# Attention and mixture-of-experts kernel: other places for the shared expert's first-layer result, an earlier load of the last expert, and waits moved at the start and the end of the attention

## The chip, the cores and the metric

The kernel runs on one core of a Trainium2 chip. The metric is the device time of one execution in microseconds (us); three executions of the kernel before were timed, and one more was profiled. TensorE is PE below, VectorE is DVE, ScalarE is ACT, GpSimd is POOL and SyncE is SP; "SPq" is the queue of DMAs that SP issues.

## What is computed

The input is 4 batches of 512 tokens with 256 channels, and a context of 4 x 512 x 128. The reference, cut to what matters:

```
x = x + tanh(g_xattn) * attention(layernorm(x), ctx)      # causal self attention + cross attention, 16 heads of 16
h = layernorm(x)
gates = sigmoid(h @ Wg);  w = top-2 of 8 experts, scaled to sum 1
shared = (silu(h @ Ws1) * (h @ Ws3)) @ Ws2
routed = sum_e w[e] * (silu(h @ We1[e]) * (h @ We3[e])) @ We2[e]
out = x + tanh(g_ffn) * (shared + routed) / 3
```

All of it is float32 with 2,048 tokens, feed-forward width 512, one shared expert and 8 routed ones.

## The kernel before, in words

The program has four stages, and each engine has its own hand-written instruction stream; semaphores order them.

**Projections** (to about 112 us). For each batch 12 outputs are projected (`OUTPUTS`: 8 of queries and keys, which are split into three bfloat16 parts and sent through memory as stacks, and 4 of values). DVE writes the values into `V` and counts them in `value_ready` (16 in all); it counts the remainders of the splits in `split_rest` (32 in all).

**Attention** (about 112 to 484 us). It runs over 16 units (batch b, head group g), each in 8 steps v. In a step PE alternates between the scores by keys of this unit (`key_scores`, L1207, four heads; ACT exponentiates them, L550), the scores of the unit two ahead (`score_unit`, L1192 and L1195; DVE takes their maxima, L726, and PE may not run more than two of them ahead) and the product with the values of an earlier step (`times_values`, L1221). Ahead of the first step PE waits for all of `split_rest` and for all of `value_ready`. DVE writes the last two values (L697) at the very end of its projections. After the last product ACT copies the sums (`copy_o`, L565), PE transposes the copy (`o_to_rows`, L1235), DVE divides (`normalize`), POOL adds the two kinds of attention (`add_types`, L1006), and only then PE transposes the result (`y_to_columns`, L1250).

**Shared expert** (about 484 to 574 us). PE runs over 4 chunks c of 512 tokens and 4 pieces f of the width: `shared_up` (L1380) makes the two first-layer products of a piece (m = 0, then m = 1, into PSUM banks of their own), ACT takes the tanh, and DVE writes the hidden piece into `hTs[c % 2]` (L900). From chunk 1 on, each piece is followed by `shared_down` (L1389) of one tile of 128 tokens of the chunk before; four of them are left for the end. DVE adds x to each (`shared_out`, L908), and SP sends the tile out (L446). Here the rest of the last batch's attention, the router and the choice of slots lie between the pieces. From 522 to 563 us POOL scatters each token's row twice into `routed_rows` by 32 indirect DMAs (L1089, semaphores `scattered`).

**Routed experts** (from about 576 us). 39 tiles of 128 rows are read back (`xrow`, four buffers; L456 for the first four, L461 after), transposed (`rows_to_columns`, L1346), taken through the expert of the tile (`up` L1357, L1364, `down` L1371) and added to the output by POOL (L1101). The weights of the 8 experts and of the shared one lie in nine slots of the array `arena`. Ahead of the first `up` PE waits for all 8 experts (`expert_w_in`).

`hTs[0]`, which takes the hidden pieces of chunks 0 and 2, lies in the slot of expert 7 (`arena[:, (EXPERTS - 1) * w_words // NW ...]`). So that slot is free only when the products of chunk 2 are done. SP's order around this follows from it: experts 0 to 3 after the attention, 4, 5 and 6 behind output tiles 1, 3 and 5, expert 7 behind output tile 11, then output tile 12, then the wait for all scatters and the four reads of rows, then output tiles 13 to 15. `sp.wait_ge(yout_ready, YO0 + t + 1)` holds SP ahead of each output tile.

Of the kernel before, what the change touches and what calls it, by code (L numbers as in the profile page):

```python
# [26 lines left out]
ALU = mybir.AluOpType  # L27
# [3 lines left out]
P = 128  # L31
BATCH, SEQ, DM, DC = 4, 512, 256, 128
HEADS, HD = 16, 16
EXPERTS, FF, TOPK = 8, 512, 2
# [32 lines left out]
def build(nc, x, ctx_in, w_proj, w_cross, w_out, part_bias, row_params, Wg, Ws1, Ws3, Ws2, We1, We3, We2, out):  # L67
    with ExitStack() as ctx:
# [72 lines left out]
        def cut2(words):  # L141
# [39 lines left out]
        hTs = [words.rearrange("p (f t) -> p f t", f=FT) for words in (  # L181
            arena[:, (EXPERTS - 1) * w_words // NW:(EXPERTS - 1) * w_words // NW + FT * SEQ],
            arena2[:, 2 * 8 * G * 32:2 * 8 * G * 32 + FT * SEQ])]
# [47 lines left out]
        emap = rcut(RTILES).bitcast(I32)  # L231
        pad = sb("pad", [P, XW])
# [130 lines left out]
        def _(sp):  # L363
# [80 lines left out]
            for t in range(NTILE):  # L444
                sp.wait_ge(yout_ready, YO0 + t + 1)
                sp.dma_start(out_tiles[t], yout[:, t % 2]).then_inc(row_out[t % 2], 16)  # L446
                if t in (1, 3, 5):
                    load_expert(4 + t // 2)
                if t == 3 * QT - 1:

                    load_expert(EXPERTS - 1)
                if t == 3 * QT:
                    for h in range(HALVES):
                        sp.wait_ge(scattered[h], 16 * 2 * NTILE // HALVES)
                    for r in range(4):
                        sp.dma_start(xrow[:, r], ro[r]).then_inc(row_in[r], 16)  # L456
# [210 lines left out]
        def _(dve):  # L667
# [225 lines left out]
            def shared_hidden(c, f):  # L893
# [6 lines left out]
                dve.tensor_tensor(hTs[c % 2][:, f], gated[:, i % 2], ps[:, 3 + i % 2], ALU.mult).then_inc(sh_hid, 1)  # L900

            def shared_out(t):
                dve.wait_ge(sh_down, t + 1)
                if t == 0:
                    dve.wait_ge(xr_kept, BATCH - 1)
# [210 lines left out]
        def _(pe):  # L1116
# [81 lines left out]
            def key_scores(b, g, v, h):  # L1198

                y, j, q0 = key_tile(v)  # L1200
                bank, ring = b_bank(b, g, h)
                if (g, v) == (2, 0):
                    ring = 2
                    if bank == A_BANK:
                        pe.wait_ge(a_maxed, AMAX0 + 16 * G * BATCH)
# [4 lines left out]
            def times_values(b, g, v):  # L1210
                y, j, q0 = key_tile(v)
                u = G * b + g
                if v == 0:
                    pe.wait_ge(v_staged, u + 1)
                if j == 0:
# [115 lines left out]
            pe.wait_ge(value_ready, NVALUE * BATCH)  # L1331
# [7 lines left out]
            o_to_rows(G * BATCH - 1, 0, job(BATCH, "prev", "y"))  # L1339
# [34 lines left out]
            def shared_up(c, f):  # L1374
# [3 lines left out]
                for m in range(2):  # L1378
                    for k in range(KT):
# [4 lines left out]
            def shared_down(t):  # L1384
# [3 lines left out]
                for f in range(FT):  # L1388
                    mm = pe.matmul(ps[:, 5 + t % 2, 0:DM], hTs[c % 2][:, f, P * tok:P * tok + P], w2[:, EXPERTS, f],  # L1389
# [108 lines left out]
```

## Time and profile before

| | |
|---|---|
| Three runs | 823.30, 825.69 (median) and 829.02 us |
| Profiled execution | 824.11 us, of which the span of the core is 822.4 us |
| Granted TensorE clock, mean over the span | 0.991 of full speed |
| PE busy | 773.2 us, 94% of the span |
| DVE, ACT, POOL busy | 436.8, 394.0 and 236.4 us |
| DMA | 80.06 MB, mean 97 GB/s |
| Chain of work that ended last, by engine | PE 80%, DVE 7%, ACT 5%, issue 4%, DMA 2% |

The page divides the span into 40 slices of about 20.6 us. PE's busy digit is 8 or 9 in all but slice 0 and the last, and the granted clock's digit is 9 in all but slice 28 (576 to 596 us), where it is 8, and the last one, where it is 7. So the place to look for time is the small number of moments at which PE stands.

### The profile page before, as it was taken

To read this page: it belongs to the slowest core of one execution; us is meant where nothing else is said; L and a number is where in the kernel's file an instruction comes from. 1 tells how busy PE (TensorE), PEld (TensorE's weight loads), DVE (VectorE), ACT (ScalarE), POOL (GpSimd) and SP (SyncE) were. 2 spreads that over 40 slices of the span, in tenths; PEclk is the share of its full clock that TensorE was granted. 3 is DMA by queue.
4 is the path that set the end of the run, shared out by engine and by line. 5 is a ranking of instruction groups with operands and counts; after the bars stand their busy time and mean duration, and the time that the engine had idled before them with its cause. 6 is when DMAs were issued, how large, how long until landed. Compare 5 with 4: busy or idle time off the path is not lost.

```text
span 822.4 us, 12282 instructions
## 1 busy us (share of the span) xinstructions
PE 773.2 (94%) x4012; PEld 395.1 (48%) x4013; DVE 436.8 (53%) x653; ACT 394.0 (48%) x815; POOL 236.4 (29%) x277
## 2 busy tenths in 40 slices
PE   3998989999999999999999989998999999999993
PEld 1554533333443435343343446555656566656562
DVE  1669897777788676777866126632222222222220
ACT  1443257767767776777767951110232333333331
POOL 2785441211122121221113120473032323232322
PEclk9999999999999999999999999999899999999997
DMA  8486663433432234343220044584123232323221
GB/s 235 150 233 189 161 193 92 98 98 98 105 85 63 68 82 105 99 99 85 65 55 2 9 140 168 167 281 165 35 45 45 45 45 45 45 45 46 44 45 19
DMA packets 58031, 80.06 MB, mean 97 GB/s; under 512 B 8192, under 2 KB 44800, under 8 KB 57984
## 3 DMA queue, kind: packets, MB, share of 16 engines
q1 hardware_dynamic: 49408, 68.13, 29.9%
q0 software_dynamic: 7152, 9.34, 7.0%
q10 hardware_dynamic: 1424, 1.98, 1.0%
q8 instruction: 27, 0.44, 0.2%
q14 instruction: 20, 0.16, 0.1%
HBM read 49.86 MB, written 29.56 MB: 97 GB/s over the span
## 4 chain that ended last, share of the span: by engine, by line
PE 80%; DVE 7%; ACT 5%; issue 4%; DMA 2%; POOL 1%; SPq 0%; DVEq 0%; ACTq 0%; POOLq 0%
PE ps L1357 16%; PE ps L1221 12%; PE ps L1207 12%; PE ps L1371 8%; PE ps L1192 7%; PE ps L1380 7%; DVE maxes L726 4%; PE ps L1167 4%; ACT arena L550 3%; PE ps L1389 3%; PE ps L1364 2%; PE ps L1259 2%; PE ps L1235 1%; PE ps L1346 1%; PE ps L1195 1%
## 5 line engine op out<-in xcount | busy, mean ns | idle before, releaser
L550 ACT ACTIVATE arena<-ps 128x512 f32<-128x512 f32 (+3 forms) x512 | 252.1, 520 | 97.3 <-PE ps L1207 90.6
L726 DVE TENSOR_REDUCE maxes<-ps 128x2 f32<-128x1024 f32 (+3 forms) x256 | 255.1, 1022 | 73.6 <-PE ps L1195 59.2
L1207 PE MATMUL ps<-arena 98*128 98x512 bf16 (+3 forms) x512 | 168.8, 344 | 10.1 <-ACT arena L550 3.8
L1357 PE MATMUL ps<-arena 128*128 x312 | 147.5, 596 | 0.0
L1192 PE MATMUL ps<-arena 96*128 96x512 bf16 (+3 forms) x512 | 139.3, 340 | 3.9 <-DVE maxes L726 3.2
L1207 PEld LDWEIGHTS ps<-arena 98*128 98x128 bf16 x512 | 48.3, 97 | 153.8 <-ACT arena L550 129.5
L1221 PE MATMUL ps<-arena 128*32 128x512 f32 (+3 forms) x1024 | 115.9, 524 | 2.6 <-issue 1.2
L1101 POOL DMA_INDIRECT out<-arena x39 | 60.6, 1553 | 190.3 <-ACT arena L642 187.2
L887 DVE SCALAR_TENSOR_TENSOR arena<-arena,ps 128x512 f32<-128x512 f32 x39 | 26.8, 688 | 139.1 <-ACT arena L631 139.1
L1047 POOL TENSOR_SCALAR_AFFINE_SELECT arena<-arena 128x512 f32<-128x512 f32 x64 | 40.6, 635 | 156.2 <-ACT arena L550 156.2
L1357 PEld LDWEIGHTS ps<-arena 128*128 128x128 f32 x312 | 55.8, 191 | 41.9 <-issue 40.4
L1371 PE MATMUL ps<-arena 128*128 x312 | 73.9, 380 | 0.8 <-ACT arena L636 0.8
L1192 PEld LDWEIGHTS ps<-arena 96*128 96x128 bf16 x512 | 48.5, 98 | 37.4 <-DVE maxes L726 14.6
L1371 PEld LDWEIGHTS ps<-arena 128*128 128x128 f32 x312 | 56.3, 190 | 7.5 <-issue 1.5
L1380 PE MATMUL ps<-arena 128*128 128x512 f32 x128 | 57.4, 593 | 0.0
L1195 PE MATMUL ps<-causal_b,ident_b 128*128 128x128 bf16 x256 | 51.2, 219 | 0.0
L519 ACT ACTIVATE arena<-ps,bias 128x512 bf16<-128x512 f32 x32 | 22.0, 688 | 59.6 <-PE ps L1167 57.4
L1006 POOL TENSOR_TENSOR arena<-arena 128x256 f32<-128x256 f32 x16 | 11.6, 727 | 135.0 <-DVE arena L745 135.0
L1167 PE MATMUL ps<-arena 128*128 128x512 f32 x96 | 46.5, 618 | 2.5 <-DVE arena L707 0.9
L631 ACT ACTIVATE arena<-ps 128x512 f32<-128x512 f32 x39 | 23.3, 597 | 52.0 <-PE ps L1357 52.0
L626 ACT COPY arena<-ps 128x256 f32<-128x256 f32 x39 | 14.5, 372 | 66.3 <-PE ps L1346 66.3
L988 POOL TENSOR_TENSOR arena<-arena 128x512 bf16<-128x512 f32 x32 | 36.9, 1155 | 31.8 <-ACT arena L501 30.5
(139 smaller groups left out, 735.7 us busy)
## 6 DMA issues: line engine op xcount, KB each, us to landing
stacks<-arena SPq DMA_DIRECT2D x32, 384.0 KB, 2.6
arena<-stacks SPq DMA_DIRECT2D x64, 192.0 KB, 3.6
arena<-in_We SPq DMA_DIRECT2D x24, 512.0 KB, 8.5
arena<-stacks SPq DMA_DIRECT2D x64, 128.0 KB, 3.5
arena<-routed_rows SPq DMA_DIRECT2D x39, 129.0 KB, 2.1
arena<-stacks SPq DMA_DIRECT2D x64, 64.0 KB, 3.7
routed_rows<-pad SPq DMA_DIRECT2D x9, 387.0 KB, 4.6
xall<-in_x SPq DMA_DIRECT2D x4, 512.0 KB, 8.9
```

Of the source, the lines that this page charges most:

```text
L550: act.activation(prob[:, v % 4, h, q0:SEQ], ps[:, b_bank(b, g, h)[0], q0:SEQ], ACT.Exp, scale=SCALE).then_inc(exp_done, 1)
L726: dve.tensor_reduce(maxes[:, r, y, 2 * pair:2 * pair + 2, qt], ps[:, slot:slot + 2, 0:keys], AX, ALU.max).then_inc(a_maxed, 1)
L1047: pool.affine_select(out=diag, in_=diag, compare_op=ALU.is_ge, fill=0.0, base=0, pattern=[[0, G], [1, P]], channel_multiplier=-1).then_inc ...
L1101: pool.indirect_dma_start(out=out[:, :], out_offset=bass.IndirectOffsetOnAxis(ap=xrow[:, r, DM:DM + 1].bitcast(mybir.dt.uint32), axis=0), ...
L1167: mm = pe.matmul(bank, wproj[:, t, k, P * half:P * half + P], xnT[:, k], start=k == 0, stop=k == KT - 1)
L1192: mm = pe.matmul(ps[:, slot + s, 0:keys], stk[0:ROWS, g, 2 * y, h, P * qt:P * qt + P], stk[0:ROWS, g, 2 * y + 1, h, 0:keys], start=True, s ...
L1195: mm = pe.matmul(ps[:, slot + s, keys - P:keys], ident_b[:], causal_b[:], start=False, stop=True)
L1207: pe.matmul(ps[:, bank, q0:SEQ], stk[0:STACKED, g, 2 * y + 1, h, P * j:P * j + P], stk[0:STACKED, g, 2 * y, h, q0:SEQ], start=True, stop=T ...
L1221: mm = pe.matmul(ps[32 * h:32 * h + 32, O_BANK, q0:SEQ], vaug[:, g % 2, v, h], prob[:, v % 4, h, q0:SEQ], start=j == 0, stop=j == QT - 1)
L1357: mm = pe.matmul(ps[:, 1 + 2 * m + r % 2], xT[:, r % 2, k], w13[:, e, m, k], start=k == 0, stop=k == KT - 1)
L1371: mm = pe.matmul(ps[:, DOWN_BANK, 0:DM], hT[:, r % 2, f], w2[:, e, f], start=f == 0, stop=f == FT - 1)
L1380: mm = pe.matmul(ps[:, 1 + 2 * m + i % 2], w13[:, EXPERTS, m, k, P * f:P * f + P], xTs[c][:, k], start=k == 0, stop=k == KT - 1)
```

## The change

The change does four things.

1. The hidden pieces of chunks 0 and 2 no longer lie in expert 7's slot. `hTs[0]` becomes a list of four places: two in `spare` (words of `V` behind the rows and the routing's arrays), one where `xstage` begins, and one behind `hTs[1]`. For these, DVE waits ahead of its first hidden piece for `v_staged` (all values of the attention staged) and for `xr_kept` (the staged rows of batch 2 copied away); a wait for the latter ahead of its first `shared_out` goes.
2. SP loads expert 7 behind output tile 7 instead of tile 11.
3. SP waits for the scatters and asks for the first four tiles of rows behind output tile 11, ahead of tile 12, instead of behind tile 12.
4. PE's wait for all 16 `value_ready` ahead of the attention becomes a wait for 15 ahead of the second head's scores and one for 16 ahead of the first product with values. At the end of the attention the transposes `o_to_rows` move from in front of the shared expert's first piece to between its m = 0 and m = 1 products.

```diff
-        hTs = [words.rearrange("p (f t) -> p f t", f=FT) for words in (
-            arena[:, (EXPERTS - 1) * w_words // NW:(EXPERTS - 1) * w_words // NW + FT * SEQ],
-            arena2[:, 2 * 8 * G * 32:2 * 8 * G * 32 + FT * SEQ])]
...
+        spare = rcut(2 * SEQ)
+        odd_at = 2 * 8 * G * 32
+        columns_at = odd_at + FT * SEQ
...
+        hTs = [[spare[:, 0:SEQ], spare[:, SEQ:2 * SEQ], arena2[:, stage_at:stage_at + SEQ],
+                arena2[:, columns_at:columns_at + SEQ]],
+               [arena2[:, odd_at + SEQ * f:odd_at + SEQ * (f + 1)] for f in range(FT)]]
...
-                if t in (1, 3, 5):
+                if t in (1, 3, 5, 7):
                     load_expert(4 + t // 2)
                 if t == 3 * QT - 1:
 
-                    load_expert(EXPERTS - 1)
-                if t == 3 * QT:
                     for h in range(HALVES):
                         sp.wait_ge(scattered[h], 16 * 2 * NTILE // HALVES)
...
+                if i == 0:
+                    dve.wait_ge(v_staged, G * BATCH)
+                    dve.wait_ge(xr_kept, BATCH - 1)
...
-                if t == 0:
-                    dve.wait_ge(xr_kept, BATCH - 1)
...
+                if (b, g, v, h) == (0, 0, 0, 1):
+
+                    pe.wait_ge(value_ready, NVALUE * BATCH - 1)
...
+                    if u == 0:
+                        pe.wait_ge(value_ready, NVALUE * BATCH)
...
-            pe.wait_ge(value_ready, NVALUE * BATCH)
...
-            o_to_rows(G * BATCH - 1, 0, job(BATCH, "prev", "y"))
...
+                    if m and i == 0:
+                        o_to_rows(G * BATCH - 1, 0, job(BATCH, "prev", "y"))
```

On SP, from output tile 6 to the end of the shared expert, the kernel before issues this (L437 to L439 are the three weight arrays of one expert, `routed_rows` the rows read back):

```order
L446 DMA out<-arena 128x256 [waits yout_ready] x6
L437 DMA arena<-in_We 128x2x512
L438 DMA arena<-in_We 128x2x512
L439 DMA arena<-in_We 128x4x256
L446 DMA out<-arena 128x256 [waits yout_ready]
L456 DMA arena<-routed_rows 128x258 [waits scattered1,scattered0]
L456 DMA arena<-routed_rows 128x258 x3
L446 DMA out<-arena 128x256 [waits yout_ready] x3
```

The changed kernel issues this in the same stretch:

```order
L453 DMA out<-arena 128x256 [waits yout_ready] x2
L444 DMA arena<-in_We 128x2x512
L445 DMA arena<-in_We 128x2x512
L446 DMA arena<-in_We 128x4x256
L453 DMA out<-arena 128x256 [waits yout_ready] x4
L461 DMA arena<-routed_rows 128x258 [waits scattered1,scattered0]
L461 DMA arena<-routed_rows 128x258 x3
L453 DMA out<-arena 128x256 [waits yout_ready] x4
```

The three weight DMAs moved ahead of four output tiles, and the four reads of rows ahead of one; between the scatters' wait and the reads nothing else stands now.

On PE, at the end of the attention, the kernel before has this (L1221 the last product with values, L1235 the transposes of the copied sums, L1380 the shared expert's first piece, L1250 `y_to_columns`):

```order
L1221 MATMUL ps<-arena 32x128 [waits masked,exp_done]
L1221 MATMUL ps<-arena 32x128 x3
L1235 MATMUL ps<-ident,arena 128x128 [waits misc_free,o_copied]
L1235 MATMUL ps<-ident,arena 128x128 x3
L1380 MATMUL ps<-arena 128x512 [waits shared_w_in]
L1380 MATMUL ps<-arena 128x512 x3
L1250 MATMUL ps<-ident,arena 128x128 [waits misc_free,y_added]
```

The changed kernel has the following there:

```order
L1232 MATMUL ps<-arena 32x128 [waits masked,exp_done]
L1232 MATMUL ps<-arena 32x128 x3
L1391 MATMUL ps<-arena 128x512 [waits shared_w_in]
L1391 MATMUL ps<-arena 128x512
L1246 MATMUL ps<-ident,arena 128x128 [waits misc_free,o_copied]
L1246 MATMUL ps<-ident,arena 128x128 x3
L1391 MATMUL ps<-arena 128x512 x2
L1261 MATMUL ps<-ident,arena 128x128 [waits misc_free,y_added]
```

Two of the four products of the first piece now stand between the last product with values and the transposes; the other two still stand ahead of `y_to_columns`. (A float32 matmul of this listing is two records of the trace.)

## Rows read from the trace of the kernel before

**Rows 1.** The waits of PE: releaser, us in total, times, longest us.
```profile
PE ps L1127 <- DVE arena L678: 11.1, 1, 11.1
PE ps L1346 <- DMA arena<-routed_rows: 3.9, 1, 3.9
```

**Rows 2.** Timeline of PE, shared to routed experts: start, duration, line, count, idle before.
```profile
565.42 7.07 PE L1389 MATMUL ps<-arena 128*128 128x256 f32 x32
576.43 0.69 PE L1346 MATMUL ps<-ident,arena 128*128 128x128 f32 x2 [3.94 <-DMA arena<-routed_rows]
576.91 3.62 PE L1389 MATMUL ps<-arena 128*128 128x256 f32 x8
...
580.75 5.68 PE L1357 MATMUL ps<-arena 128*128 x12
586.27 0.60 PE L1364 MATMUL ps<-ident,arena 128*128 128x128 f32 x4
586.71 1.88 PE L1357 MATMUL ps<-arena 128*128 x4
588.43 0.38 PE L1346 MATMUL ps<-ident,arena 128*128 128x128 f32 x2
588.65 1.89 PE L1371 MATMUL ps<-arena 128*128 x8
590.38 1.88 PE L1357 MATMUL ps<-arena 128*128 x4
```

**Rows 3.** Busy time by stretch: PE, PEld, DVE, ACT, POOL, clock, DMA share, GB/s.
```profile
549.00:565.00 16.00, 16.00 (x51) 9.31 (x50) 6.04 (x10) 1.81 (x4) 10.82 (x13) 1.00 0.36 128
565.00:568.00 3.00, 3.00 (x14) 2.46 (x13) 1.40 (x3) 0.00 (x0) 0.00 (x0) 1.00 0.00 0
575.00:581.00 6.00, 4.57 (x13) 3.75 (x14) 0.91 (x2) 0.38 (x2) 0.00 (x0) 0.50 0.34 116
```

**Rows 4.** Timeline of SP's DMA issues, end of the shared expert: start, duration.
```profile
543.19 25.01 SPq L446 DMA_DIRECT2D out<-arena  x6
568.24 0.44 SPq L437 DMA_DIRECT2D arena<-in_We  x1
...
570.38 2.05 SPq L456 DMA_DIRECT2D arena<-routed_rows  x4
```

**Rows 5.** The page's DMA issues: count, KB each, median us from issue to landing.
```profile
arena<-routed_rows SPq DMA_DIRECT2D x39, 129.0 KB, 2.1
```

**Rows 6.** The 32 scatters of line 1089: first and last start, landing.
```profile
L1089 POOL DMA_INDIRECT routed_rows<-V x32: 956/960/1243, 522.1 to 562.2; - x32
...
DMA to landing us min/median/max: 2.5/4.5/7.9
```

**Rows 7.** Timeline of all engines, end of the attention.
```profile
482.72 0.42 PE L1221 MATMUL ps<-arena 128*32 128x128 f32 x8 [0.75 <-POOL arena L1047]
...
483.84 0.66 PE L1235 MATMUL ps<-ident,arena 128*128 128x128 f32 x4 [0.70 <-ACT arena L565]
...
484.33 3.60 PE L1380 MATMUL ps<-arena 128*128 128x512 f32 x8
...
485.33 0.72 POOL L1006 TENSOR_TENSOR arena<-arena 128x256 f32<-128x256 f32 x1 [2.76 <-DVE arena L745]
...
487.77 1.04 PE L1250 MATMUL ps<-ident,arena 128*128 128x128 f32 x8
```

**Rows 8.** Timeline of all engines, start of the attention.
```profile
112.36 0.74 DVE L707 SCALAR_TENSOR_TENSOR arena<-ps,bias,arena 128x512 f32<-128x512 f32 x1
113.02 1.28 DVE L697 TENSOR_TENSOR V<-ps,row_sb 128x512 f32<-128x512 f32 x2
...
114.50 0.38 PE L1207 MATMUL ps<-arena 98*128 98x512 bf16 x1 [2.42 <-issue]
...
115.35 4.63 DVE L726 TENSOR_REDUCE maxes<-ps 128x2 f32<-128x1024 f32 x4
...
119.16 0.60 PE L1192 MATMUL ps<-arena 96*128 96x512 bf16 x2
```

More of the change, by code:

```diff
@@ L231, in build @@
         emap = rcut(RTILES).bitcast(I32)
+        spare = rcut(2 * SEQ)
+        odd_at = 2 * 8 * G * 32
+        columns_at = odd_at + FT * SEQ
+        assert columns_at + SEQ <= kept_at - 2 * QT * G - KT * SEQ
+        assert stage_at + SEQ <= s2_words - 2 * DM
+        hTs = [[spare[:, 0:SEQ], spare[:, SEQ:2 * SEQ], arena2[:, stage_at:stage_at + SEQ],
+                arena2[:, columns_at:columns_at + SEQ]],
+               [arena2[:, odd_at + SEQ * f:odd_at + SEQ * (f + 1)] for f in range(FT)]]
         pad = sb("pad", [P, XW])
@@ L899, in shared_hidden @@
                 dve.wait_ge(sh_up, 2 * i + 2)
-                dve.tensor_tensor(hTs[c % 2][:, f], gated[:, i % 2], ps[:, 3 + i % 2], ALU.mult).then_inc(sh_hid, 1)
+                if i == 0:
+                    dve.wait_ge(v_staged, G * BATCH)
+                    dve.wait_ge(xr_kept, BATCH - 1)
+                dve.tensor_tensor(hTs[c % 2][f], gated[:, i % 2], ps[:, 3 + i % 2], ALU.mult).then_inc(sh_hid, 1)
             def shared_out(t):
                 dve.wait_ge(sh_down, t + 1)
-                if t == 0:
-                    dve.wait_ge(xr_kept, BATCH - 1)
                 if t >= 2:
@@ L1388, in shared_down @@
                 for f in range(FT):
-                    mm = pe.matmul(ps[:, 5 + t % 2, 0:DM], hTs[c % 2][:, f, P * tok:P * tok + P], w2[:, EXPERTS, f],
+                    mm = pe.matmul(ps[:, 5 + t % 2, 0:DM], hTs[c % 2][f][:, P * tok:P * tok + P], w2[:, EXPERTS, f],
                                    start=f == 0, stop=f == FT - 1)
```

## Prediction

> **What bounds the kernel now.** I read the page first. PE is busy over the whole span and is most of the chain that ended last; DVE and ACT have room. So the kernel is as long as PE's work plus the moments in which PE stands or runs slowly. The second view is the list of PE's waits [rows 1]: almost nothing in it is long. One wait of 11.1 us lies at the start of the projections, which the change does not touch. The next is 3.9 us for the first rows of the routed experts; ahead of the first scores of the attention it stands 2.42 us [rows 8]. The third view is the timeline at these two places and at the end of the attention [rows 2, 7, 8], and the fourth is the table by stretch, which has the granted clock [rows 3]. The reader is to see one costly place, the hand-over from the shared to the routed experts, and two cheap ones.
>
> **The hand-over.** PE ends a run of 32 records of L1389 that began at 565.42. A run of 8 such records takes 1.73 us from start to start at full clock, by the 8 of L1371 of the same shape (588.65 to 590.38) [rows 2]. So 32 take 6.88 us with 0.215 us each, and PE is free at 572.30. It is to transpose the first rows, and starts at 576.43, 4.13 us later. The releaser is the read of `routed_rows` [rows 1, 2]. Why it is late is in SP's queue: the reads were issued from 570.38 on, behind expert 7's three loads, issued from 568.24 on [rows 4]. The first read took 576.43 - 570.38 = 6.05 us to arrive, where the median of all 39 is 2.1 us [rows 5]. It stood behind 1.5 MB of weights.
>
> The stand has a second price. From 575 to 581 us the granted clock is 0.50, the lower of the two levels (1.2 of 2.4 GHz) [rows 3]. PE's path from the transposes to `up` at 580.75 took 580.75 - 576.43 = 4.32 us. At full clock it is two transposes (588.65 - 588.43 = 0.22 us), 8 records of L1389 (1.73 us) and two transposes (0.22 us), 2.17 us. So 2.15 us are clock. The 12 records of L1357 after it took 586.27 - 580.75 = 5.52 us where three runs of four take 3 x 1.72 = 5.16 us (586.71 to 588.43) [rows 2]: 0.36 us more. In all the hand-over costs 4.13 + 2.15 + 0.36 = **6.64 us** over a PE that never stands.
>
> The page "TensorE: Matmul & The Clock Gate" of the Trainium skill, in its section "What's actually happening", says that a gate halves the array's clock when PE has been idle, and gives it back after work. By that rule the slow stretch goes with the stand, the term is 6.64 us as worked out, and the trace agrees in so far as the 0.50 directly follows the stand. If the slow clock had another cause and stayed, the term would be the 4.13 us alone.
>
> What does the change make of it? Expert 7 goes behind output tile 7. Tiles 6 to 11 are issued between 543.19 and 568.20, the first and last of six about 5 us apart, so tile 7 is at about 547.5 and the load is issued from about 548 on. From 549 to 565 the DMA engines are busy only 0.36 of the time [rows 3], so 5 to 6 us of loading fit in those 16 us, and PE needs expert 7 only at 574. The rows are asked for right behind tile 11, at about 568.25, if the scatters have landed. The last scatter starts at 562.2 [rows 6], and from 565 to 568 the DMA share is 0.00 [rows 3], so they all have: this wait costs nothing. With 2.1 us for the read [rows 5] the first rows arrive at 570.4; if the four reads share the engines and the first takes 3 us, at 571.3. PE wants them at 572.30. The margin is 1.0 to 1.9 us, and the **6.64 us go**.
>
> What is behind the moved reads in SP's queue: output tile 12 goes out up to 2.05 us later, the issue of four reads [rows 4], at about 570.3 instead of 569.8, but no longer behind weights. DVE may write tile 14 only when tile 12 has left. That is at about 573, and tile 15 is then done at about 575. PE asks for it after the first `up`, 3.4 us after 574.5. It stays hidden by some 3 us.
>
> **The end of the attention.** PE's last product with values starts at 482.72 and takes 0.42 us; PE then stands 0.70 us for ACT's copy, and transposes from 483.84. `shared_up` begins at 484.33 and its 8 records end at 487.77 [rows 7]. After the change the m = 0 half (1.72 us) begins at 483.14, the transposes at 484.86, m = 1 at 485.35 (they take 484.33 - 483.84 = 0.49 us), and it ends at 487.07: **0.70 us** earlier. But the transposes are 1.02 us later, and on them hang DVE's division and POOL's addition. That addition ended at 485.33 + 0.72 = 486.05, 2.21 us after the transposes began, and would now end at 487.07, just when PE asks. So this edge has no cover left. The bounds are 0 (the chain through DVE and POOL slips by another 0.7 us) and the 0.70.
>
> **The start of the attention.** PE stands 2.42 us ahead of 114.50, until DVE has written both last values (113.02 + 1.28) [rows 8]. Now it begins with the last of `split_rest`, which DVE gives at 112.36 + 0.74 = 113.10, so at 113.2 with the signal, 1.3 us earlier: the upper bound. But DVE's own stream does not move. Its first maximum still begins at 115.35, each takes 4.63 / 4 = 1.16 us, and PE may run only two `score_unit`s ahead. So the fifth one, at 119.16, must wait for the third maximum, which ends at 115.35 + 3 x 1.16 = 118.83. With signals that is 118.87, 0.29 us earlier. I take **0.3 us**, with 0 and 1.3 as bounds; I hold to the low side because this DVE row names the limit.
>
> **What costs nothing.** The hidden pieces are written by the same instruction with the same shape. DVE's two new waits ahead of the first piece are for things long done: the last staging feeds the unit whose last product starts at 482.72 [rows 7], and the third copy of rows stands ahead of that unit's masks in POOL's stream. If they were not, `y_to_columns` and the pieces behind it would be late one for one.
>
> **The sum.** 6.64 + 0.70 + 0.3 = **7.6 us**. Against its own execution of 824.11 us (822.4 us of span and 1.7 us around it) this gives 816.5. That execution is below the median of the three runs, 825.69; from there it would be 818.1. The median of the four is 824.9, and I forecast 824.9 - 7.6 = **817.3 us**. All stages behind a gain are PE's own stream with waits that follow it, so they shift as a whole.
>
> **The rivals.**
> (a) *The rows come late all the same, by a little.* Expert 7's load now lies amid the scatters. Landings of scatters ranged to 7.9 us [rows 6]; if the last needs that, it lands at 562.2 + 7.9 = 570.1, and the rows at 572.2 to 573.1. That is at most 0.8 us of stand and hardly any slow clock, and if the load holds up more of them, 1 to 3 us. For it: both go over the same engines. Against it: the load should be over by 555. Gain 4.5 to 6.8 us, time 818 to 820.5.
> The page "DMA: Bandwidth & Descriptors" of the Trainium skill says, in its section "Back-pressure in remote DMA" and for transfers between cores, that stalled writes stall the other queues of the same DMA engine too. Here that would work for (a), as the scatters are another queue than SP's; no row shows it.
> (b) *The stand has another cause and stays*: the change does not do what it says, for instance because the read itself is slow after scatters or the weights come late. Then only the 1.0 us of the two ends are left, 823.9. Against it: all 39 reads have a median of 2.1 us.
> (c) *It becomes slower.* One mechanism: SP waits for the scatters ahead of tile 12, and POOL is held up by the load. Rows would arrive 2.1 us after the last landing; they arrived at 576.43, and the two ends give 1.0 us. So it turns to a loss when the last scatter lands later than 576.43 + 1.0 - 2.1 = 575.3, 13 us after its start. Longest seen is 7.9 us. At 17 us it would be 4 us of loss, 829.
> (d) *The start gives its whole 1.3 us* instead of 0.3: 816.3.
>
> **How the numbers follow.** Forecast 0.68, (a) 0.14, (b) 0.07, (c) 0.03, (d) 0.08. A change of under 1% (8.3 us, below 817.4 or above 833.9) is about what a measurement of this kernel can't tell from none. The runs before differ by 5.7 us among themselves, so a median of a few has an uncertainty of about 1.5 us either way. The forecast stands on the limit: of its 0.68 a little over half counts as faster, of (d) three quarters, of the others nearly nothing. That gives faster 0.46, same 0.51, slower 0.03. The range from 814.5 (the whole sum from the lower executions with (d)) to 821.5 (case (a)) leaves out (b) and (c) and the edges of the noise.
>
> **What the profile would show.** The 3.9 us wait for `routed_rows` is gone from PE's waits, the clock between the last `shared_down` and the first `up` is 1.00, and the first `up` begins about 7 to 7.5 us earlier (near 573.5). The reads of rows are issued near 567.2 and land in 2 to 3 us. The first transposes of y begin near 486.7, and the fifth `score_unit` near 118.87. It is wrong if the wait or the 0.50 is still there, if a new wait ahead of `up` for weights or for tile 15 has taken its place, or if PE's new waits in the attention eat the 0.3 us.

## The result, and the profile after

| | before | after |
|---|---|---|
| Runs taken for the comparison | 823.76 us median of 6 (820.95 to 829.02) | 817.01 us median of 6 (816.4 to 817.9) |
| Ratio, with its 95% interval | | 0.9911 (0.9890 to 0.9932) |
| Span of the profiled execution | 822.4 us | 814.8 us |
| The same kernel once more, on another occasion | 824.95 us median of 19 (821.37 to 826.72) | 820.13 us median of 7 (816.1 to 821.29), ratio 0.9939 (0.9915 to 0.9962) |

The kernel became 0.9% faster in the first comparison and 0.6% in the second. The two profiled executions differ by 822.4 - 814.8 = 7.6 us of span. The medians differ by 6.75 us in the first comparison and by 4.82 us in the second. Why the second gives less is taken up further down; the cause is narrowed there, not shown.

The list of PE's waits after the change, to be read against [rows 1] (releaser, us in total, times, longest us):

```profile
PE ps L1133 <- DVE arena L683: 10.8, 1, 10.8
...
PE ps L1198 <- DVE maxes L731: 3.8, 9, 0.8
...
PE ps L1216 <- issue: 1.1, 1, 1.1
```

The wait for `routed_rows` is gone. The wait ahead of the first scores, 2.42 us in [rows 8], is 1.1 us. The list before also had 3.2 us of waits for maxima (L1198 now, L1192 then), of which there are 3.8 now; that is the new limit at the start.

The hand-over, which answers to [rows 2] (timeline of PE: start, duration, line, count, and the idle time before where there is any):

```profile
565.11 6.21 PE L1400 MATMUL ps<-arena 128*128 128x256 f32 x28
571.15 0.38 PE L1355 MATMUL ps<-ident,arena 128*128 128x128 f32 x2
571.37 1.89 PE L1400 MATMUL ps<-arena 128*128 128x256 f32 x8
573.10 0.38 PE L1355 MATMUL ps<-ident,arena 128*128 128x128 f32 x2
573.32 5.37 PE L1366 MATMUL ps<-arena 128*128 x12
578.53 0.60 PE L1373 MATMUL ps<-ident,arena 128*128 128x128 f32 x4
```

No row ends with an idle time, so PE did not stand. One number will serve for all experiments on this place: **the hand-over**, from the moment PE is free of the long run of `shared_down` to the first transposes of hidden rows (L1364 before, L1373 here). Before it was 586.27 - 572.30 = 13.97 us, now it is 578.53 - 571.15 = 7.38 us.

SP's issues in the same stretch, which answer to [rows 4]:

```profile
546.44 0.43 SPq L444 DMA_DIRECT2D arena<-in_We  x1
...
551.21 15.81 SPq L453 DMA_DIRECT2D out<-arena  x4
567.12 1.82 SPq L461 DMA_DIRECT2D arena<-routed_rows  x4
568.99 5.16 SPq L453 DMA_DIRECT2D out<-arena  x4
```

Expert 7 is asked for at 546.4 and the rows at 567.12. In the profile of the changed kernel these four reads took 2.2 to 2.7 us to land. With 2.2 us for the first, which I take to be the shortest, its rows were there at 569.3, 1.8 us ahead of PE. The page's row of granted clock shows that the slice at 0.8 is gone; only the last one is lower:

```profile
PEclk9999999999999999999999999999999999999997
```

The end of the attention, which answers to [rows 7]:

```profile
482.14 0.42 PE L1232 MATMUL ps<-arena 128*32 128x128 f32 x8 [0.75 <-POOL arena L1053]
482.49 1.98 PE L1391 MATMUL ps<-arena 128*128 128x512 f32 x4
...
484.31 0.60 PE L1246 MATMUL ps<-ident,arena 128*128 128x128 f32 x4
...
485.75 0.73 POOL L1012 TENSOR_TENSOR arena<-arena 128x256 f32<-128x256 f32 x1 [3.76 <-DVE arena L750]
...
486.54 1.09 PE L1261 MATMUL ps<-ident,arena 128*128 128x128 f32 x8
```

From the last product with values to `y_to_columns` it is 486.54 - 482.14 = 4.40 us, where it was 487.77 - 482.72 = 5.05 us.

The start of the attention, which answers to [rows 8] (L811 is DVE's product `tbp`, L994 a subtraction of POOL, L1000 POOL's memset of the values' buffer):

```profile
110.01 1.94 PE L1184 MATMUL ps<-arena 128*128 128x256 f32 x8
...
113.07 0.38 PE L1216 MATMUL ps<-arena 98*128 98x512 bf16 x1 [1.11 <-issue]
...
113.76 1.15 POOL L994 TENSOR_TENSOR arena<-arena 128x512 bf16<-128x512 f32 x1 [1.80 <-ACT arena L506]
114.08 0.98 DVE L811 TENSOR_SCALAR tbp<-row_sb,tanh_g 128x256 f32<-128x256 f32 x1
...
114.86 1.95 POOL L1000 MEMSET arena<- 128x2048 f32 x1
...
115.05 4.60 DVE L731 TENSOR_REDUCE maxes<-ps 128x2 f32<-128x1024 f32 x4
...
116.32 0.60 PE L1198 MATMUL ps<-arena 96*128 96x512 bf16 x2 [0.58 <-DVE maxes L731]
...
118.58 0.61 PE L1198 MATMUL ps<-arena 96*128 96x512 bf16 x2
```

As one execution starts its attention a little earlier or later than another, I count here from the start of the last value projection (L1184, in the kernel before L1178 at 110.15). The fifth `score_unit` came 119.16 - 110.15 = 9.01 us after it before, and 118.58 - 110.01 = 8.57 us after it now.

### The profile page after: what moved, and what is told of

It reads as the page before. It is cut to its first block, busy times and chain, and to the rows that moved or that the text cites. A ratio compares the mean times of both kernels' runs of the same rounds, so it can differ in the third digit from the quotient of the medians.

```text
span 814.8 us, 12284 instructions
## 1 busy us (share of the span) xinstructions
PE 771.0 (95%) x4012; PEld 393.4 (48%) x4013; DVE 436.7 (54%) x653; ACT 393.9 (48%) x815; POOL 236.9 (29%) x277
## 4 chain that ended last, share of the span: by engine, by line
PE 79%; DVE 8%; ACT 4%; issue 4%; POOL 2%; DMA 2%; POOLq 0%; DVEq 0%; ACTq 0%
PE ps L1366 17%; PE ps L1232 12%; PE ps L1216 12%; PE ps L1380 8%; PE ps L1198 7%; PE ps L1391 7%; DVE maxes L731 5%; PE ps L1400 3%; ACT arena L555 3%; PE ps L1173 3%; PE ps L1373 2%; PE ps L1270 2%; PE ps L1246 1%; PE ps L1201 1%; PE ps L1355 1%
## 5 line engine op out<-in xcount | busy, mean ns | idle before, releaser
L1198 PE MATMUL ps<-arena 96*128 96x512 bf16 (+3 forms) x512 | 139.3, 340 | 4.7 <-DVE maxes L731 3.8
L1380 PE MATMUL ps<-arena 128*128 x312 | 73.9, 380 | 0.8 <-ACT arena L641 0.8
L1198 PEld LDWEIGHTS ps<-arena 96*128 96x128 bf16 x512 | 48.3, 98 | 38.8 <-DVE maxes L731 16.4
L1380 PEld LDWEIGHTS ps<-arena 128*128 128x128 f32 x312 | 56.3, 190 | 7.5 <-issue 1.5
L994 POOL TENSOR_TENSOR arena<-arena 128x512 bf16<-128x512 f32 x32 | 36.9, 1156 | 31.7 <-ACT arena L506 30.4
L647 ACT ACTIVATE arena<-ps,arena 128x256 f32<-128x256 f32 x39 | 18.5, 474 | 52.5 <-PE ps L1380 52.5
```

Source lines behind the costliest of these rows:

```text
L1198: mm = pe.matmul(ps[:, slot + s, 0:keys], stk[0:ROWS, g, 2 * y, h, P * qt:P * qt + P], stk[0:ROWS, g, 2 * y + 1, h, 0:keys], start=True, s ...
L1380: mm = pe.matmul(ps[:, DOWN_BANK, 0:DM], hT[:, r % 2, f], w2[:, e, f], start=f == 0, stop=f == FT - 1)
```

## The experiments

All twelve runs, in the order in which they ran. "Hand-over" is the number defined above; a dash says that it isn't given, as nothing there was changed. The runs fall into three occasions, and each ratio is to the kernel before on the same occasion: its median was 824.14 us (25 times) beside the first four runs, 824.95 us (19) beside after_again to best_load_late, and 825.90 us (7) beside the last four. So times of one occasion can be compared directly, and across occasions the ratios.

| run | median us (range, runs) | ratio to before (interval) | span of its profile | hand-over |
|---|---|---|---|---|
| places | 824.25 (820.20 to 828.16, 10) | 0.9994 (0.9971 to 1.0016) | 822.6 | 14.45 |
| swap | 825.97 (823.85 to 827.92, 10) | 1.0012 (0.9996 to 1.0027) | 824.6 | 13.11 |
| rows_late | 817.37 (816.57 to 820.17, 4) | 0.9912 (0.9882 to 0.9941) | 815.9 | 7.38 |
| load_late | 826.16 (822.69 to 830.05, 10) | 1.0018 (0.9998 to 1.0038) | 825.1 | 10.76 |
| after_again | 820.13 (816.10 to 821.29, 7) | 0.9939 (0.9915 to 0.9962) | 815.1 | - |
| best | 816.00 (815.46 to 816.87, 6) | 0.9903 (0.9885 to 0.9921) | 814.1 | 7.38 |
| no_start | 819.04 (816.94 to 820.55, 5) | 0.9936 (0.9914 to 0.9957) | 816.0 | - |
| best_load_late | 821.37 (820.51 to 822.87, 10) | 0.9960 (0.9946 to 0.9975) | 821.0 | 13.44 |
| best_no_start | 818.68 (818.36 to 819.55, 4) | 0.9912 (0.9884 to 0.9940) | 816.6 | 7.38 |
| b_no_end | 816.67 (one run) | | 814.9 | - |
| b_end_later | 817.73 (one run) | | 816.0 | - |
| b_load_10 | 815.65 (one run) | | 813.9 | 7.38 |

### places: only the new places

```diff
# on the kernel before: hTs as a list of the four new places, DVE's waits with it
+                if i == 0:
+                    dve.wait_ge(v_staged, G * BATCH)
+                    dve.wait_ge(xr_kept, BATCH - 1)
+                dve.tensor_tensor(hTs[c % 2][f], gated[:, i % 2], ps[:, 3 + i % 2], ALU.mult).then_inc(sh_hid, 1)
```

> The kernel before with one edit: the hidden pieces of chunks 0 and 2 in the four new places, with DVE's waits that belong to them. Expert 7 is still loaded behind output tile 11, the rows are still asked for behind tile 12, and the waits at both ends of the attention are as before. Theory (the places only permit the earlier load): the same time as before within 0.3 us in the profile, with PE's stand for routed_rows of 3.9 us and the clock of 0.50 still there. Rival (the places themselves cost or give something, for instance through slower DVE writes into V or the two new waits): DVE's product into the new places would take another time than 0.69 us, or PE would be off by 0.5 us and more between 484 and 565 us.

The time is that of before. DVE's product is 0.69 us in either place, and PE's first `project_out` stood at 492.14 where it was 492.08. The stand was 4.74 us here instead of 3.94. So no cost or gain of the places themselves shows; they are the permission for what follows.

### rows_late: the rows asked for behind tile 12 again

```diff
-                if t == 3 * QT - 1:
+                if t == 3 * QT:
```

> The changed kernel with one part undone: the four tiles of rows are asked for behind output tile 12 again; expert 7 stays behind tile 7. Theory (the weights ahead of the rows were the cost, the place of the request behind tile 11 or 12 is worth little): the request goes out at about 568.9 instead of 567.1, the first rows arrive at 571.2 to 571.6 where PE wants them at 571.15, so PE stands 0 to 0.5 us, the clock stays at 1.00, and the time is at most 0.5 us over the changed kernel. Rival (the earlier request carries part of the gain): 1.8 us later, one for one.

The timeline of PE:

```profile
566.46 6.21 PE L1400 MATMUL ps<-arena 128*128 128x256 f32 x28
572.50 0.38 PE L1355 MATMUL ps<-ident,arena 128*128 128x128 f32 x2
...
579.88 0.60 PE L1373 MATMUL ps<-ident,arena 128*128 128x128 f32 x4
```

The hand-over is 579.88 - 572.50 = 7.38 us, as in the changed kernel to the hundredth, with no idle time. By this run the earlier request is worth nothing on its own: 1.8 us of margin cover the tile between, but only just. The request went out at 570.19, and with 2.2 us for the first read its rows were there at 572.39, 0.1 us ahead of PE.

### load_late: expert 7 behind tile 11 again

```diff
-                if t in (1, 3, 5, 7):
+                if t in (1, 3, 5):
                     load_expert(4 + t // 2)
                 if t == 3 * QT - 1:
 
+                    load_expert(EXPERTS - 1)
```

> The changed kernel with the other part undone: expert 7 is loaded behind output tile 11 again, ahead of the request for rows, which also stays behind tile 11. Theory: the request goes out at about 568.7 and its first read takes the 6 us of the kernel before, so rows arrive near 574.7; PE stands 3.5 us from 571.15, and slow clock follows that costs about 2 us. The time is 5 to 6 us over the changed kernel. Rival (the rows' request one tile earlier gives the gain): under 2 us over the changed kernel.

```profile
581.44 0.44 PE L1356 MATMUL ps<-ident,arena 128*128 128x128 f32 x2 [3.11 <-DMA arena<-routed_rows]
```

The stand is back, for the rows. The hand-over is 588.90 - 578.14 = 10.76 us, 3.38 us over the changed kernel and not 5 to 6, since the clock granted between 578 and 586 us stayed at 1.00 in this execution. But the whole was 9 us slower, and its profile is 7 us late long before the hand-over. That was not expected. Against the profile of the changed kernel it is 1.0 us late at the last value projection (111.05 for 110.01), 5.6 us at POOL's first addition into `xall` (152.25 for 146.64) and 7.0 us at its last (441.15 for 434.14). The 4.6 us in between lie at the start of the attention, which the part on after_again and best takes up. The last 1.4 us come with a granted clock of 0.93 and 0.64 between 276 and 284 us, and why it fell there stays open.

### swap: on the kernel before, the rows first and expert 7 behind them

```diff
                 if t == 3 * QT - 1:
 
-                    load_expert(EXPERTS - 1)
-                if t == 3 * QT:
                     for h in range(HALVES):
...
                         sp.dma_start(xrow[:, r], ro[r]).then_inc(row_in[r], 16)
+                    load_expert(EXPERTS - 1)
```

> The kernel before with one edit on SP alone: behind output tile 11 it asks for the first four tiles of rows first and loads expert 7 behind them. The hidden pieces stay in expert 7's slot. Theory (what costs is the order in the queue, but the weights need their own 6 us): the rows arrive in time at about 570.5, and PE now stands for expert 7 ahead of the first up, from 574.5 until about 576.5 to 577.5, so 2 to 3 us of stand with at most 1 us of slow clock. Gain 3 to 4.5 us over before. Rival A (only the rows' place in the queue mattered): gain of the whole 6.6 us. Rival B (weights behind the rows are as bad): gain under 1.5 us.

The timeline of PE, and one row of the table by stretch (PE, PEld, DVE, ACT, POOL, clock, DMA share, GB/s):

```profile
575.31 0.38 PE L1345 MATMUL ps<-ident,arena 128*128 128x128 f32 x2
...
581.47 7.11 PE L1356 MATMUL ps<-arena 128*128 x12 [3.83 <-issue]
588.42 0.60 PE L1363 MATMUL ps<-ident,arena 128*128 128x128 f32 x4
```

```profile
583.00:584.00 1.00, 1.00 (x2) 0.34 (x1) 0.00 (x0) 0.00 (x0) 0.00 (x0) 0.50 0.03 8
```

The rows are in time, at 575.31 PE goes straight on. Then it stands 3.83 us ahead of the first `up`, which waits for expert 7, and the clock falls behind that stand as it did before. The 12 records of L1356 take 588.42 - 581.47 = 6.95 us instead of 5.16. The hand-over is 13.11 us against 13.97: 0.86 us won where I expected 3 to 4.5. I had put the landing of the weights at 576.5 to 577.5 and the clock at 1 us; from PE's free moment that is 4.2 to 5.2 us, and it was 6.1 us here, with 1.8 us of clock behind it. The gain is that of my rival B (under 1.5 us), reached by the stand that the theory named. With the load behind tile 11, both orders in the queue make PE wait, for the rows or for the weights. The load has to be earlier, and that needs the new places.

### best_load_late: load_late without the disturbance at the start

The kernel is best (below) with load_late's edit.

> The kernel best with expert 7 loaded behind output tile 11 again, ahead of the request for rows: load_late once more, but with DVE's constants out of the way, so that the start can't blur it. Theory (the weights ahead of the rows cost a stand and, most times, slow clock): 3.4 us over best where the clock stays at 1.00 as in the profile of load_late, 5 to 6 us where it falls. Rival (loading late costs nothing once the request for rows comes behind tile 11): under 1 us over best.

```profile
575.72 0.44 PE L1356 MATMUL ps<-ident,arena 128*128 128x128 f32 x2 [4.22 <-DMA arena<-routed_rows]
576.00 2.97 PE L1401 MATMUL ps<-arena 128*128 128x256 f32 x8
...
584.78 0.60 PE L1374 MATMUL ps<-ident,arena 128*128 128x128 f32 x4
```

```profile
577.00:578.00 1.00, 1.00 (x4) 0.77 (x3) 0.48 (x1) 0.00 (x0) 0.00 (x0) 0.50 0.01 2
```

PE was free at 571.34 (28 records from 565.30 on), so the hand-over is 584.78 - 571.34 = 13.44 us. That is 6.06 us over best, and the median is 821.37 - 816.00 = 5.4 us over it. This is the hand-over's price with all else equal: 575.72 - 571.34 = 4.38 us in which PE does nothing (4.22 us by the row) and about 1.7 us of slow clock.

### b_load_10: expert 7 behind tile 10

```diff
-                if t in (1, 3, 5, 7):
-                    load_expert(4 + t // 2)
+                if t in (1, 3, 5, 10):
+                    load_expert(min(4 + t // 2, EXPERTS - 1))
```

> The kernel best with expert 7 loaded behind output tile 10 instead of tile 7: issued about 5 us ahead of the request for rows, where the scatters are nearly over. Theory (what counts is that the 1.5 MB are through when the rows are asked for): the load takes 5 to 6 us, the rows come 0 to 1.5 us late by their normal 2.3 us of landing, PE stands 0 to 0.5 us, the clock stays at 1.00. Rival (any weights in the queue shortly before cost the whole 6 us): the stand and the clock of best_load_late.

```profile
561.24 0.43 SPq L444 DMA_DIRECT2D arena<-in_We  x1
...
566.48 1.82 SPq L461 DMA_DIRECT2D arena<-routed_rows  x4
```

Asked for 5.2 us ahead of the rows, the weights disturb nothing: the hand-over is 577.87 - 570.49 = 7.38 us. Behind tile 11, 1.6 us ahead of the rows, they cost 6 us. So by this one run the load could stand three tiles later than the change puts it.

### after_again and best: the collision at the start

In swap and load_late the attention began badly. The rows of DVE's `tbp` and of POOL's memset in swap, and those of load_late with PE's wait behind them:

```profile
114.74 2.73 DVE L805 TENSOR_SCALAR tbp<-row_sb,tanh_g 128x256 f32<-128x256 f32 x1
...
115.51 1.81 POOL L993 MEMSET arena<- 128x2048 f32 x1
```

```profile
115.12 2.73 DVE L812 TENSOR_SCALAR tbp<-row_sb,tanh_g 128x256 f32<-128x256 f32 x1
...
115.89 1.81 POOL L1001 MEMSET arena<- 128x2048 f32 x1
...
119.09 1.03 PE L1199 MATMUL ps<-arena 96*128 96x512 bf16 x2 [2.33 <-DVE maxes L732]
```

`tbp` takes 2.73 us here and ends at 117.47 (swap), 0.15 us behind the memset's end at 117.32. In the changed kernel it took 0.98 us and ended at 115.06, 0.15 us behind the end of POOL's subtraction at 114.91. Up to there swap has the program of the kernel before, where `tbp` took 0.99 us, and load_late that of the changed one. To test it, DVE's two constants were moved; that kernel is best, and after_again is the changed kernel itself, once more beside it:

```diff
-            dve.wait_ge(tanh_ready, 1)
-            dve.tensor_scalar(tbp[:], rowb[:, 2], tanh_g[:, 0:1], None, ALU.mult).then_inc(tbp_ready, 1)
-
-            dve.tensor_scalar(ffn_c[:], tanh_g[:, 1:2], 0.5 / (1 + TOPK), None, ALU.mult).then_inc(ffn_c_ready, 1)
...
                             unit_max(G * b + g + 2, g % 2, 2 * v + 1)
+                        if first and (g, v) == (0, 5):
+                            dve.wait_ge(tanh_ready, 1)
+                            dve.tensor_scalar(tbp[:], rowb[:, 2], tanh_g[:, 0:1], None, ALU.mult).then_inc(tbp_ready, 1)
+                            dve.tensor_scalar(ffn_c[:], tanh_g[:, 1:2], 0.5 / (1 + TOPK), None,
+                                              ALU.mult).then_inc(ffn_c_ready, 1)
```

> The changed kernel itself, once more, on the chip of the three runs beside it. In the profiles so far the same instruction of DVE, the product tbp at the start of the attention, took 0.98 us (before, changed, places, rows_late) or 2.73 us (swap, load_late) while a memset of POOL ran beside it, and where it took 2.73 us PE stood or ran at a clock of 0.50 behind it. Theory (it is chance which of the two happens, and it is no part of the change): the times of the changed kernel lie near 817 us with some of 820 us and above. Rival (the changed kernel is always near 817): no time over 819 us.

> The changed kernel with one more edit on DVE: the two constants tbp and ffn_c are computed behind the maxima of step 5 of the first unit, instead of ahead of the first maximum. Theory (DVE's stream limits the start of the attention, and the collision with POOL's memset lies in it): the first maximum begins 1.1 us earlier, at about 114.0 in the clock of the changed kernel's profile, PE's waits for maxima of 0.58 us and the like behind it go, and the fifth score_unit comes 0.4 to 0.8 us earlier. The median is 0.5 us below the changed kernel's where that has no collision, and there are no times above 819 us. Rival (the start is limited by ACT's exponentials or by the scores): under 0.2 us. Rival (the constants just move the wait, since POOL needs tbp in the second unit): no gain.

```profile
110.26 1.94 PE L1184 MATMUL ps<-arena 128*128 128x256 f32 x8
...
114.33 4.61 DVE L731 TENSOR_REDUCE maxes<-ps 128x2 f32<-128x1024 f32 x4
...
118.04 0.60 PE L1198 MATMUL ps<-arena 96*128 96x512 bf16 x2
```

```profile
115.11 1.80 POOL L1000 MEMSET arena<- 128x2048 f32 x1
...
130.04 0.34 DVE L792 TENSOR_SCALAR tbp<-row_sb,tanh_g 128x256 f32<-128x256 f32 x1
```

With no POOL work beside it `tbp` takes 0.34 us. So 0.98 is, by these times, already a collision (with POOL's subtraction that ran from 113.76 to 114.91), and 2.73 is one with the memset too. The memset shows who came first: it took 1.95 or 1.96 us in the five profiles where `tbp` took 0.98 or 0.99 us, and 1.80 or 1.81 us both in the three with 2.73 us and in the six where `tbp` was moved away. So in the first case the memset seems to have given way to `tbp` by 0.15 us, and in the second `tbp` to the memset. The fifth `score_unit` comes 118.04 - 110.26 = 7.78 us after the last value projection, 0.79 us earlier than in the changed kernel, and the wait of 0.58 us for a maximum is gone.

The changed kernel's seven times fall into two groups, 816.1, 816.8, 817.1 and 820.1, 820.5, 820.7, 821.3. best has six times from 815.46 to 816.87 and none above. That fits the expectation, but so few times don't show that best removes the upper group: the first comparison of the changed kernel had six times from 816.4 to 817.9 and none above either. That the upper group is the collision is not shown. Its profile was taken in the lower group (`tbp` 0.98 us), and the three profiles with 2.73 us (swap, load_late, no_start) are of other kernels. What was measured in every execution is the mean granted clock: 0.991 for all four of the upper group, 0.994 or 0.995 for the lower one. I estimate from this that 0.004 x 818 = 3.3 us of the 3 to 5 us between the groups are slow clock.

The collision and the slow clock are two things. In no_start `tbp` took 2.73 us and the clock stayed up: the first transposes of maxima came 119.61 - 109.77 = 9.84 us after the last value projection instead of 118.73 - 110.15 = 8.58, so 1.3 us later. In swap they came 121.74 - 110.67 = 11.07 us after it, 2.5 us later, and the clock had fallen before the collision could reach PE (timeline of PE, and one row of the table by stretch):

```profile
115.02 0.58 PE L1206 MATMUL ps<-arena 98*128 98x512 bf16 x1 [2.41 <-issue]
```

```profile
115.00:116.00 1.00, 0.98 (x3) 0.42 (x4) 1.00 (x1) 0.30 (x1) 1.00 (x2) 0.50 0.00 0
```

Here the 0.50 begins at the end of PE's stand for the values, which the kernel before has too (2.42 us), and PE then never stands for a maximum. In load_late it was the other way about: the clock was at 1.00 until 119 us, PE stood 2.33 us for a maximum that the collision had held back, and the 0.50 began with the end of that stand. So a collision can bring the slow clock with it, but the slow clock also comes without one, and the upper group may be either.

### no_start and best_no_start: one wait for all values again

```diff
+            pe.wait_ge(value_ready, NVALUE * BATCH)
             pe.wait_ge(ones_rows, 2 * G)
```

(with the two finer waits taken out).

> The changed kernel with the part at the start of the attention undone: PE waits for all 16 value_ready ahead of the first scores again. Theory: the stand ahead of the first scores is 2.4 us again, and the fifth score_unit comes 0.43 us later than in the changed kernel, counted from the start of the last value projection, so the kernel is 0.4 us longer without a collision. Rival (the finer wait frees the whole 1.3 us of the stand): 1.3 us longer.

This run says nothing on the edit: its profile has the collision, and its five times are spread from 816.94 to 820.55 us.

> The kernel best with the part at the start of the attention undone (PE waits for all 16 value_ready ahead of the first scores). Here DVE's constants no longer stand ahead of its first maximum, so neither the collision nor DVE's stream covers the stand. Theory (in the changed kernel DVE's stream held the gain of the finer wait to 0.43 us): counted from the start of the last value projection, the fifth score_unit comes 0.8 to 1.2 us later than in best (8.6 to 9.0 us instead of 7.8). Rival (the finer wait is worth 0.4 us whatever DVE does): 0.4 us later.

```profile
110.20 1.94 PE L1184 MATMUL ps<-arena 128*128 128x256 f32 x8
...
114.56 0.38 PE L1213 MATMUL ps<-arena 98*128 98x512 bf16 x1 [2.41 <-issue]
...
119.21 0.60 PE L1198 MATMUL ps<-arena 96*128 96x512 bf16 x2
```

119.21 - 110.20 = 9.01 us against 7.78 in best: here the finer wait is worth 1.23 us, nearly all of the 1.3 us by which it shortens the stand, where in the changed kernel it was worth 0.44. So DVE's stream held the rest. The two kernels ran on different occasions, and their ratios to the kernel before, 0.9912 (0.9884 to 0.9940) and 0.9903 (0.9885 to 0.9921), are the same within their intervals; so the 1.23 us are shown by the profiles alone. The spans of the two profiles differ by 2.5 us. The rest is one more piece, a granted clock of 0.79 between 272 and 280 us, in the middle of the attention, which costs 1.4 us by POOL's additions into `xall`, as in load_late; what caused it, and whether it belongs to the edit, stays open.

### b_no_end and b_end_later: the place of the transposes

```diff
# on best: in both, o_to_rows leaves its place between m = 0 and m = 1
-                    if m and i == 0:
-                        o_to_rows(G * BATCH - 1, 0, job(BATCH, "prev", "y"))
...
# b_no_end: behind the last product with values
             times_values(BATCH - 1, G - 1, 7)
+            o_to_rows(G * BATCH - 1, 0, job(BATCH, "prev", "y"))
...
# b_end_later: behind both products of the first piece
                     shared_up(c, f)
                     if (c, f) == (0, 0):
+                        o_to_rows(G * BATCH - 1, 0, job(BATCH, "prev", "y"))
```

> The kernel best with the transposes o_to_rows back in front of the shared expert's first piece. Theory: from the start of the last product with values to the start of y_to_columns the changed kernel takes 4.40 us (482.14 to 486.54) and the kernel before 5.05 us (482.72 to 487.77), so here 5.05 us, 0.65 us more, with a stand of 0.7 us for ACT's copy. Rival (the gain at the end came with another part of the change): 4.4 us.

> The kernel best with the transposes o_to_rows one half piece later still, behind both products m = 0 and m = 1 of the first piece. Theory (the place between the halves is the latest that costs nothing, since DVE's division and POOL's addition hang on it): the addition ends 1.7 us later, about 2.2 us after the transposes, and PE stands about 1.7 us ahead of y_to_columns, which comes 1.6 to 1.8 us later than in best. Rival (there is cover left): PE does not stand.

The end of the attention in b_no_end, and in b_end_later:

```profile
481.78 0.43 PE L1232 MATMUL ps<-arena 128*32 128x128 f32 x8 [0.75 <-POOL arena L1053]
...
486.83 1.04 PE L1261 MATMUL ps<-ident,arena 128*128 128x128 f32 x8
```

```profile
481.96 0.43 PE L1232 MATMUL ps<-arena 128*32 128x128 f32 x8 [0.75 <-POOL arena L1053]
...
488.08 1.09 PE L1261 MATMUL ps<-ident,arena 128*128 128x128 f32 x8 [1.62 <-POOL arena L1012]
```

b_no_end takes 5.05 us, that of the kernel before. b_end_later takes 6.12 us, 1.72 us more than the 4.40 of the changed kernel, and PE stands for POOL's addition. The place between the two halves wins 0.65 us, and the one later place that was run loses that and 1.07 us more.

## Why the prediction came out as it did, point by point

- **The bound and the cheap places.** PE's stream was the kernel, and its stands were the thing to price. The spans differ by 7.6 us, the sum of the forecast was 7.6 us, and the time forecast was 817.3 us for 817.01 measured. The agreement of the time owes something to luck: the baseline of 824.9 us was a median of four executions, later medians were 823.76 to 825.9, and the medians moved by 6.75 us and, the second time, by 4.82 us, not by 7.6. The bounds of 817.4 and 833.9 us in the prediction count from another baseline, 825.69 us, than the forecast does.
- **The hand-over, forecast 6.64 us.** Measured 13.97 - 7.38 = 6.59 us. The parts are as forecast: no stand, no slow clock. The 0.05 us between them are in the 12 records of `up`, which took 578.53 - 573.32 = 5.21 us at full clock, where I had taken 5.16. The arrival that I gave, 570.4 to 571.3, is in the time of the kernel before; PE is 1.15 us earlier here, so it is 569.3 to 570.2, and 569.3 was measured. That tile 12 goes out later stayed hidden, as forecast.
- **What makes it.** I counted both of SP's edits in one term. The runs split it: undoing expert 7's earlier load alone brings back 6.06 of the 6.59 us (best_load_late), undoing the earlier request alone brings back nothing (rows_late, 0.00 us), and the new places alone give nothing (places). How much the late load costs differs from profile to profile: 3.38 us where the clock stays up (load_late), and 7.07 us in places, which has the queue's order of the kernel before, where it was 6.59.
- **The end, forecast 0.70 us.** Measured 0.65 us. That no cover is left was right: behind both halves, the transposes cost 1.72 us.
- **The start, forecast 0.3 us.** Measured 0.44 us, and here a step missed. I wrote that "DVE's own stream does not move". It moved a little: DVE's first maximum came 115.35 - 110.15 = 5.20 us after the last value projection before, and 115.05 - 110.01 = 5.04 us now. Before, it began just behind the end of PE's first product of maxima (114.72 + 0.60 = 115.32), which now ends earlier; I had taken its start for DVE's own work. The 0.29 us of the forecast and these 0.16 us make 0.45. The limit itself was named rightly, as best_no_start shows.
- **Rival (a), the rows a little late.** Its first half happened: with expert 7's load among them the scatters landed in 5.7 us by the median, where it was 4.5 in [rows 6]; the longest was 8.0 instead of 7.9. The runs bear this out: 5.4 to 5.5 us in rows_late, after_again, best and best_no_start, with the load behind tile 7, and 4.0 to 4.3 us in places, swap, load_late, best_load_late and b_load_10, with the load later. It did no harm, because POOL issued at its old pace of 1.27 us and they were over in time. Rivals (b) and (c) fell with the profile, and (d), the whole 1.3 us at the start, falls for the changed kernel but holds once DVE is out of the way (1.23 us).
- **What the forecast did not have.** It took one profiled execution as typical. At the start of the attention stands an instruction that cost 0.98 or 2.73 us in kernels with the same code there, and what the prediction took for DVE's own stream has this in it, when the work is 0.34 us. The forecast put the spread of the times down to measurement; by the mean granted clocks part of it is slow clock, and the profiles show slow stretches at places that differ from one kernel's profile to another's.

## What to carry to other kernels

The transfer that PE waited for was late because of the load that stood ahead of it in its queue. So look at what stands there, and for the memory that ties the big transfer to its place; here, changing the order alone only chose for which of the two PE waited. When a wait is made finer, look at what each engine does between the wait's end and its next work: two small constants of DVE held back two thirds of what the finer wait could give. And before a spread of times is called noise, compare the durations of the same instruction, and the granted clock, across executions.

## What the runs showed of the hardware that I had not expected

- **DVE and POOL seem to hold each other up.** The same 128 x 256 product of a float32 tile in SBUF by a scalar took 0.34 us alone, 0.98 us with a subtraction of POOL beside it and 2.73 us when a memset of 1.8 us got in ahead of it as well. Where the product was the first of the two, the memset took 1.95 us. Which of the two longer ones happens changed from one kernel's profile to another's with the same code at this place. The page "SBUF — State Buffer" of the Trainium skill says, in its section "SBUF: two separate sides", that DVE's instructions in a 2-port mode and POOL's share a pair of ports as an exclusive lock for the whole instruction; the ends agree with it (`tbp` at 117.47, the memset at 117.32). In which mode `tbp` ran, no trace shows.
- **The granted clock did not answer to stands of the same length in the same way each time.** Behind stands of PE of 3.94 us (before), 4.74 us (places) and 4.22 us (best_load_late) for rows and of 3.83 us (swap) for weights it was 0.50 for some microseconds, behind one of 3.11 us (load_late) it stayed at 1.00. Behind 2.4 us ahead of the first scores it was 0.50 in swap and 1.00 in the kernel before. The slow stretch at the hand-over cost 2.5 us in the kernel before, 1.8 us in swap and 1.7 us in best_load_late.
- **A version with lower times than both.** best has a ratio of 0.9903 (0.9885 to 0.9921) to the kernel before, where the changed kernel had 0.9939 (0.9915 to 0.9962) beside it and 0.9911 (0.9890 to 0.9932) in the first comparison. Its times are within 1.5 us of each other. How large its gain over the changed kernel is stays open, as the two comparisons of that kernel differ by more than the 0.8 us of the profile's start.
